# Row softmax of a graph network: one exchange of carries for the upward and the downward scan, row flags formed once, one DMA per row block and part

**Profiler page.** How to read it: one execution, slowest core, us unless ns; L and a number is a source line. 1 busy time by engine, 2 the same in 40 slices (tenths; PEclk the granted TensorE clock), 3 DMA queues, 4 the chain that set the end, 5 groups by cost and what they waited for, 6 DMA issues and landing times. The chain is left out here.

```text
span 2701.2 us, 25873 instructions
## 1 busy us (share of the span) xinstructions
PE 1404.1 (52%) x5742; PEld 842.1 (31%) x5742; DVE 1884.7 (70%) x3916; ACT 795.8 (29%) x1636; POOL 1462.7 (54%) x1409
## 2 busy tenths in 40 slices
PE   1443333325666688883665777507777533233332
PEld 1333333322333444441333455303333222111211
DVE  4887777775777599995886999766667665454543
ACT  0332222213455356661211555402222111010100
POOL 7777777737777566640001777500000077777776
PEclk9555655667878799996887999857777776566555
DMA  4433333331112233330011444300000011111010
GB/s 159 122 106 105 105 105 106 110 84 39 48 48 51 74 106 108 105 100 18 34 39 51 125 125 127 99 20 15 25 21 21 26 22 24 24 23 24 22 22 13
DMA packets 118512, 175.58 MB, mean 65 GB/s; under 512 B 36928, under 2 KB 43182, under 8 KB 118324
## 3 DMA queue, kind: packets, MB, share of 16 engines
q1 hardware_dynamic: 72052, 129.98, 14.3%
q0 software_dynamic: 44800, 44.60, 8.8%
q10 hardware_dynamic: 1600, 0.33, 0.1%
HBM read 89.27 MB, written 86.87 MB: 65 GB/s over the span
## 5 line engine op out<-in xcount | busy, mean ns | idle before, releaser
L447 POOL DMA_INDIRECT GA<-table,look_i x600 | 619.0, 1032 | 509.3 <-PEq L1440 230.0
L1596 POOL DMA_INDIRECT GA<-table,look_i x200 | 204.4, 1022 | 476.0 <-PEq L1670 415.4
L453 PE MATMUL P<-ident,GA 128*128 128x128 f32 x500 | 104.3, 345 | 449.2 <-DMA GA<-table,look_i 213.3
L253 POOL DMA_INDIRECT GA<-in_x,src_i x200 | 214.5, 1072 | 79.8 <-issue 71.4
L1604 POOL DMA_INDIRECT out_x<-work,seg_i x200 | 211.4, 1057 | 61.0 <-issue 61.0
L477 PE MATMUL P<-center,work 128*128 128x128 f32 x800 | 148.7, 346 | 179.6 <-DVE work L1662 177.1
L253 POOL DMA_INDIRECT GB<-in_x,dst_i x200 | 201.0, 1005 | 61.0 <-issue 61.0
L453 PEld LDWEIGHTS P<-ident,GA 128*128 128x128 f32 x500 | 70.4, 174 | 478.9 <-DMA GA<-table,look_i 227.7
L495 ACT ACTIVATE work<-P 128x512 f32<-128x512 f32 x100 | 59.7, 597 | 504.8 <-PE P L477 504.7
L596 PE MATMUL P<-center,work 128*128 128x128 f32 x984 | 159.6, 311 | 93.7 <-ACT work L639 68.8
L477 PEld LDWEIGHTS P<-center,work 128*128 128x128 f32 x800 | 134.5, 254 | 205.3 <-issue 117.3
(11 more groups left out here) (320 smaller groups left out, 3457.2 us busy)
## 6 DMA issues: line engine op xcount, KB each, us to landing
table<-work SPq DMA_DIRECT2D x175, 256.0 KB, 2.6
XN<-in_x SPq DMA_DIRECT2D x98, 256.0 KB, 2.7
out_x<-work SPq DMA_DIRECT2D x98, 256.0 KB, 2.3
GA<-table,look_i POOLq DMA_INDIRECT x800
XN<-in_src_pad SPq DMA_DIRECT2D x13, 512.0 KB
cols<-in_dst_pad SPq DMA_DIRECT2D x50, 128.5 KB, 4.8
table<-XD SPq DMA_DIRECT2D x1, 6400.0 KB
src_wide<-in_src_pad SPq DMA_DIRECT2D x12, 512.0 KB, 5.2
```

Source lines behind the costliest of these rows:

```text
L253: pool.indirect_dma_start(buf[:, s % 2, j * D:(j + 1) * D], None, a["x"], bass.IndirectOffsetOnAxis(ap=look[:, s * 8 + j:s * 8 + j + 1], a ...
L447: pool.indirect_dma_start(GA[:, par, j * D:(j + 1) * D], None, table_k, bass.IndirectOffsetOnAxis(ap=look[:, s * 8 + j:s * 8 + j + 1], axis=0)
L453: ins = pe.transpose(dst[:, q * 128:(q + 1) * 128], src[:, q * 128:(q + 1) * 128], ident[:, :])
L1596: pool.indirect_dma_start(GA[:, par, j * D:(j + 1) * D], None, table[3], bass.IndirectOffsetOnAxis(ap=look_i[:, r * 8 + j:r * 8 + j + 1], ...
```

**Old kernel.**

| | us |
|---|---|
| median of 3 runs | 2699.44 (2697.21 to 2706.01) |
| the profiled execution, its own time | 2703.02 |
| the span of its trace | 2701.2 |
| VectorE busy | 1884.7 (70%) |
| GpSimd busy | 1462.7 (54%) |
| TensorE busy, matmuls | 1404.1 (52%) |
| ScalarE busy | 795.8 (29%) |

**Reference program.**

```python
m = jax.ops.segment_max(att, dst, num_segments=N)
expv = jnp.exp(att - m[dst])
denom = jax.ops.segment_sum(expv, dst, num_segments=N)
w = expv / denom[dst]
```

**Change tried.** The four scans with an exchange each become two rounds, `scans`, one for the maximum and one for the sum. A round scans upward into one tile and downward into another from the same values, exchanges the carries of both directions together, and scans both again. The maximum over a run is then the larger of the two directions, and the sum over a run is the upward sum plus the downward sum less the value itself; the products with `row_last` go. Inside a round the scans of all heads and both directions are issued with no wait between them; the carry scans read the rows from PSUM. The flags of whole partitions are formed once for four masks, at the start of the first softmax block (`whole_runs`), with a new mask `row_low`, and kept for the second block. With `own`, ScalarE's exponential of the edge values starts before the values of the own edges are shifted. Each block of logits is loaded by one DMA, and each bfloat16 part is stored by one DMA as soon as it is formed.

```diff
@@ -243,8 +243,11 @@
         ends = sb("ends", [128, 2 * HEADS])
+        runs = sb("runs", [128, 4 * HEADS])
         carry = cols[0:HEADS, 0, 0:512].bitcast(F32)
-        carry_in = sb("carry_in", [128, HEADS])
+        carry_in = sb("carry_in", [128, 2 * HEADS])
+        row_low = equal
+        run_rows = cols[0:HEADS, 1, 0:512].bitcast(F32)
@@ -731,19 +734,20 @@
             rest = work[:, 4096 + 6 * 512:4096 + 6 * 512 + K * RC]
             all_ = lambda m: m[:, :].rearrange("p (o c) -> p o c", o=1).to_broadcast([128, K, RC])
 
+            by_head = lambda rows_: rows_.rearrange("h (p c) -> p h c", p=128)
+            N_PARTS = 2 + own
+
             @block.sync
             def _(sp):
-                for t, lo in ((L, 0), (T, K), (LO, 2 * K)) if own else ((L, 0), (T, K)):
-                    for h in range(K):
-                        sp.dma_start(t[:, h, :], logits[lo + h, :].rearrange("(p c) -> p c", p=128)).then_inc(S("load"), 16)
-                sp.wait_ge(S("weights"), 1)
+                for t, lo in ((L, 0), (T, K), (LO, 2 * K))[:N_PARTS]:
+                    sp.dma_start(t, by_head(logits[lo:lo + K, :])).then_inc(S("load"), 16)
                 for part in range(PARTS):
-                    for h in range(K):
-                        sp.dma_start(weights[part * K + h, :].rearrange("(p c) -> p c", p=128),
-                                     half[part][:, h * RC:(h + 1) * RC]).then_inc(S("store"), 16)
-                sp.wait_ge(S("store"), 16 * K * PARTS)
-
-            rounds = [0]
+                    sp.wait_ge(S("weights"), part + 1)
+                    sp.dma_start(by_head(weights[part * K:(part + 1) * K, :]),
+                                 half[part].rearrange("p (h c) -> p h c", h=K)).then_inc(S("store"), 16)
+                sp.wait_ge(S("store"), 16 * PARTS)
+
+            up_in, down_in = carry[0:K, 0:129], carry[0:K, 256:385]
 
             @block.vector
             def _(dve):
@@ -754,52 +758,63 @@
                     ins.then_inc(S("dve"), 1)
                     dve.wait_ge(S("dve"), step[0])
 
-                def scan(src, dst, mask, op0, op1, start, down=False):
-
-                    rounds[0] += 1
-                    r = rounds[0]
-                    d = (lambda x: x[:, ::-1]) if down else (lambda x: x)
-                    for h in range(K):
-                        link(dve.tensor_tensor_scan(d(dst[:, h, :]), d(mask[:, :]), d(src[:, h, :]), start, op0, op1))
-                    edge = 0 if down else RC - 1
-                    link(dve.tensor_copy(ends[:, 0:K], dst[:, :, edge]))
-                    link(dve.tensor_reduce(red[:, 0:1], mask[:, :], AX, A.min))
-                    link(dve.tensor_copy(ends[:, HEADS:HEADS + K], red[:, 0:1].to_broadcast([128, K])))
+                def whole_runs():
+
+                    for i, mask in enumerate((row_neg, row_low, row_same, row_more)):
+                        link(dve.tensor_reduce(red[:, i:i + 1], mask[:, :], AX, A.min))
+                        link(dve.tensor_copy(runs[:, i * HEADS:(i + 1) * HEADS], red[:, i:i + 1].to_broadcast([128, HEADS])))
+
+                def scans(src, up, down, up_mask, down_mask, op0, op1, start, r):
+
+                    def every(begin_up, begin_down):
+                        for h in range(K):
+                            dve.tensor_tensor_scan(up[:, h, :], up_mask[:, :], src[:, h, :], begin_up(h), op0, op1)
+                        for h in range(K):
+                            ins = dve.tensor_tensor_scan(down[:, h, ::-1], down_mask[:, ::-1], src[:, h, ::-1], begin_down(h), op0, op1)
+                        link(ins)
+                    every(lambda h: start, lambda h: start)
+                    dve.tensor_copy(ends[:, 0:K], up[:, :, RC - 1])
+                    link(dve.tensor_copy(ends[:, HEADS:HEADS + K], down[:, :, 0]))
                     dve.nop().then_inc(S("ends"), 1)
+                    dve.memset(up_in[:, 0:1], start)
+                    link(dve.memset(down_in[:, 128:129], start))
                     dve.wait_ge(S("ends_row"), r)
-                    link(dve.tensor_copy(carry[0:K, 0:256], P[0][0:K, 0:256]))
-                    link(dve.memset(carry[0:K, 256:385], start))
-                    into = carry[0:K, 256:384] if down else carry[0:K, 257:385]
-                    link(dve.tensor_tensor_scan(d(into), d(carry[0:K, 128:256]), d(carry[0:K, 0:128]), start, op0, op1))
+                    flags = run_rows[0:K, 256 * (r - 1):256 * r]
+                    dve.tensor_tensor_scan(up_in[:, 1:129], flags[:, 0:128], P[0][0:K, 0:128], start, op0, op1)
+                    link(dve.tensor_tensor_scan(down_in[:, 127::-1], flags[:, 255:127:-1], P[0][0:K, 255:127:-1], start, op0, op1))
                     dve.nop().then_inc(S("carry"), 1)
                     dve.wait_ge(S("carry_in"), r)
-                    link(dve.tensor_copy(carry_in[:, 0:K], P[1][:, 0:K]))
-                    for h in range(K):
-                        link(dve.tensor_tensor_scan(d(dst[:, h, :]), d(mask[:, :]), d(src[:, h, :]), carry_in[:, h:h + 1], op0, op1))
-
-                def spread(t, dst):
-
-                    link(dve.tensor_tensor(t, t, all_(row_last), A.mult))
-                    scan(t, dst, row_more, A.mult, A.add, 0.0, down=True)
-
-                dve.wait_ge(S("load"), 16 * K * (2 + own))
+                    link(dve.tensor_copy(carry_in[:, 0:2 * K], P[1][:, 0:2 * K]))
+                    every(lambda h: carry_in[:, h:h + 1], lambda h: carry_in[:, K + h:K + h + 1])
+
+                if not own:
+                    link(dve.tensor_scalar(row_low[:, :], row_more[:, :], -1.0, BIG, A.add, A.mult))
+                    whole_runs()
+                    dve.nop().then_inc(S("runs"), 1)
+                    dve.wait_ge(S("run_rows"), 1)
+                    link(dve.tensor_copy(run_rows, P[2][0:HEADS, :]))
+                dve.wait_ge(S("load"), 16 * N_PARTS)
                 if own:
                     link(dve.tensor_tensor(L, L, T, A.add))
                 else:
                     link(dve.scalar_tensor_tensor(L, L, shift, T, A.add, A.add))
                 link(dve.scalar_tensor_tensor(L, L, slope, L, A.mult, A.max))
-                scan(L, T, row_neg, A.add, A.max, -BIG)
-                spread(T, R)
+                scans(L, T, R, row_neg, row_low, A.add, A.max, -BIG, 1)
+                link(dve.tensor_tensor(R, R, T, A.max))
                 if own:
                     link(dve.scalar_tensor_tensor(LO, LO, slope, LO, A.mult, A.max))
                     link(dve.tensor_tensor(R, R, LO, A.max))
-                    link(dve.tensor_tensor(LO, LO, R, A.subtract))
                 link(dve.tensor_tensor(L, L, R, A.subtract))
                 dve.nop().then_inc(S("shifted"), 1)
-                dve.wait_ge(S("exp"), 1 + own)
-                scan(X, T, row_same, A.mult, A.add, 0.0)
-                spread(T, R)
                 if own:
+                    link(dve.tensor_tensor(LO, LO, R, A.subtract))
+                    dve.nop().then_inc(S("own_shifted"), 1)
+                dve.wait_ge(S("exp"), 1)
+                scans(X, T, R, row_same, row_more, A.mult, A.add, 0.0, 2)
+                link(dve.tensor_tensor(T, T, X, A.subtract))
+                link(dve.tensor_tensor(R, R, T, A.add))
+                if own:
+                    dve.wait_ge(S("own_exp"), 1)
                     link(dve.tensor_tensor(R, R, XO, A.add))
                     link(dve.tensor_scalar(R, R, 1e-16, float(HEADS), A.add, A.mult))
                 link(dve.reciprocal(R, R))
@@ -807,26 +822,33 @@
                 flat = X.rearrange("p h c -> p (h c)")
                 for part in range(PARTS):
                     link(dve.tensor_copy(half[part], flat if part == 0 else rest))
+                    dve.nop().then_inc(S("weights"), 1)
                     if part < PARTS - 1:
                         link(dve.tensor_tensor(rest, flat if part == 0 else rest, half[part], A.subtract))
-                dve.nop().then_inc(S("weights"), 1)
 
             @block.scalar
             def _(act):
                 act.wait_ge(S("shifted"), 1)
                 act.activation(X, L, ACT.Exp).then_inc(S("exp"), 1)
                 if own:
-                    act.activation(XO, LO, ACT.Exp).then_inc(S("exp"), 1)
+                    act.wait_ge(S("own_shifted"), 1)
+                    act.activation(XO, LO, ACT.Exp).then_inc(S("own_exp"), 1)
 
             @block.tensor
             def _(pe):
-                for r, down in enumerate((False, True, False, True)):
+                if not own:
+                    pe.wait_ge(S("runs"), 1)
+                    for i in range(4):
+                        ins = pe.transpose(P[2][0:HEADS, 128 * i:128 * i + 128], runs[:, HEADS * i:HEADS * (i + 1)], ident[:, :])
+                    ins.then_inc(S("run_rows"), 1)
+                for r in range(2):
                     pe.wait_ge(S("ends"), r + 1)
-                    pe.transpose(P[0][0:K, 0:128], ends[:, 0:K], ident[:, :])
```

(8 more changed lines are left out.)

**Forecast.** Two short softmax blocks were taken as bounded by one VectorE chain with nothing beside it. Gains of 17.9 - 1.9 + 1.55 + 0.66 + 4.2 + 0.9 = 23.3 us from the median of 2699.44 gave 2676, range 2669 to 2688.

**After the run.** New time over old: 0.9918, so faster.

The changed kernel takes 2679.38 us (median of 6 runs, 2675.69 to 2681.97), the kernel before 2701.59 beside it (6 runs, 2697.21 to 2706.01). The ratio is 0.9918 with a 95% interval of 0.9905 to 0.9931, so 18.6 to 25.7 us less; the medians differ by 22.2. Forecast were 2676 us and a gain of 23.3. The profiled execution of the changed kernel took 2675.69 us with a span of 2673.9; its span is 27.3 shorter than that of the kernel before, more than the medians show. Whether that is the change is the first thing to read.

The account below looks back on a forecast made before the run.

Parts of the forecast that it names:

- The overlap of scans: Inside a group of scans: without a wait the next scan starts 0.08 us before the last ends, 0.11 gained each.
- the further transpose: TensorE's extra transpose at the second wait of a round: between nothing and another 0.41 us, taken as 0.18.
- the four halves: Maximum and sum halves of the one-head and four-head softmax blocks: together 17.9 us less, 13.5 without overlapping scans.
- The flags: Start of the one-head block: 4.39 us of new steps against a load wait of 2.49, ending 1.9 us late.
- the 1.50: Between the four-head block's halves: shifting values before the own edges' values hides ScalarE's exponential, a forecast gain of 1.55 us.
- The first rival: VectorE starts no scan before the last one ended: gain 18.9 us, time 2680.5; chance 0.22.
- The second rival: Wide DMAs slow to issue and start: store gain 3.5 us, load loses 1.4, time about 2679; chance 0.08.
- The third: Stage after the four-head block runs at a lower clock, 24 us more at 0.70, 32 at 0.68; chance 0.06.
- The load: Start of the four-head block: wide loads in place of twelve issues, 7.86 us before, gain 0.9, at most 1.35.
- the floor of 6.51: Least time for the four-head load, in us: 2.49 - 0.80 + 4.82, the last being the DMA engines' busy time.
- The stores of the four-head block: One wide store left behind the last cast: gain 4.2 us, from 3.7 to 5.1 before semaphore steps, landing staying 1.6.
- The outer range of the prediction: Whole range of the total time, with the first two rivals and the spread of the median: 2669 to 2688 us.

**Why the prediction was right.**

The steps came out as put. The blocks were bounded by one chain on VectorE with nothing beside it: what was taken off it left the block, no stage behind gave it back, and the two gains, of scans and of DMAs, add within 0.6. The overlap of scans, which no row of before showed for a scan, was taken from elementwise operations (0.08) and measured 0.10 with four heads (0.08 with one); the further transpose costs 0.11 (the wait before L787 is 0.52 against 0.41), not the 0.18 taken; together they make the four halves 1.0 better than forecast. A carry scan out of PSUM costs no more than one out of SBUF. The flags ended 4.6 us after the block's start, forecast 4.39, and became the wait that the forecast named. The values are shifted in time for ScalarE, and the 1.50 came.

The first rival fell with the wait behind every scan, in numbers: 0.61 against 0.47 from start to start. The Trainium skill (VectorE: DVE Perf Modes, section "The DRAIN you can't avoid") has it that chaining operations without semaphores saves nothing; its measurement is of eight copies. For scans this case's traces disagree: 32 waits cost 4.6 us. The second rival fell too: a wide DMA is issued in 0.37 to 0.94 us, about as a narrow one (0.33 to 0.98), and moves data faster. The third, a lower clock in the stage behind, did not come in any of the nine traces with the change or a part of it: the time behind the four-head block stays at 877.5 to 881.3, whenever it starts, and the granted clock of the stage behind it at 0.76.

The two large terms of the DMAs were sized wrong. The load was given 0.9 and at most 1.35; it gave 2.0 (1.7 by the means of all traces). The step that failed is the floor of 6.51, which took the 4.82 us that the DMA engines were busy as work that stays. Part of that time goes when the transfers are wide: the same data then took 46.5% of 9 us, 4.19, and ran at up to 388 GB/s. With 4.19 in place of 4.82 the same floor is 5.88, and the wide load took 5.86. The stores of the four-head block were given 4.2 and gave 3.78: the wide store is issued like a narrow one, so the better end of 5.1 held for the issues, but that the landing stays at 1.6 was wrong: the last store landed 2.7 us after its issue, which takes 1.1 of it back. The term counts the issues left behind the last cast, which the early start and the wide form both reduce; the early start has the larger part, 3.2 us by itself (7.79 to 4.55), the wide form 1.6 (7.79 to 6.19). The errors don't cancel: the halves gave 1.0 more than forecast, the load 1.1 more, the stores of the four-head block 0.4 less, and the sum was 1.5 too low against the blocks.

The forecast of the total, 2676, stands 3.4 below the measured 2679.38, of which the base explains 2.2: the median of before rose from 2699.44 to 2701.59 with three more runs, and with that base the forecast gain gives 2678.3. The gain by blocks is 24.8, by medians 22.2 and 23.9 in two sessions, and the interval of 18.6 to 25.7 holds all of them. That the medians lie nearer to the forecast of 23.3 than the blocks do is chance. The outer range of the prediction is not the sum of its own terms: 2674 less 2.2 and 2684 plus 6.6 give 2672 to 2691, not 2669 to 2688. The measured time lies in both.

**What to carry to other kernels.**

A short block with one busy engine and borders where all engines meet is worth a count instruction by instruction: there the sum of durations is the time. On VectorE leave out the wait between operations that don't need each other; it gave 0.14 us for each scan of 200 columns. When small work is moved to where "it waits anyway", compare its length with that wait (4.6 against 2.5 us here), and look for a longer one: the first block had 11.9 us idle.

**What was not expected of the hardware.**

The time that the DMA engines were busy with a load in one form is no lower limit for the same load in another. Twelve DMAs of 100 KB held them busy for 4.82 us, three of 400 KB with the same data for 4.19, at 345 to 388 GB/s in place of 120 to 280.

The early stages of the same kernel vary by several microseconds between executions (7.1 between two profiled ones), while a block that is one chain on one engine repeats within 0.4: the same one-head block took 23.36 to 23.44 in four traces, the same four-head block 52.25 to 52.63 in three. What varies in the latter are the load and the stores; between the load and the end of the last cast it took 42.80 in all three. Differences of 1 to 4 us in such a block are read from its trace, when the medians of five runs can't tell them.
